# Both layer norms of a convolution, attention and expert kernel: the turn to tokens made by a centring matrix, the squares on ScalarE

## The edit

TensorE no longer transposes with the identity `IDN`; it multiplies by `CEN` (in each half, the identity less 1/64), so a turned token comes out centred. ScalarE squares each turned group from PSUM into `SQ` and then copies it to SBUF; VectorE keeps one sum and the scaling. `SQ` is one buffer: before ScalarE squares a group, it waits until VectorE has summed the group before. VectorE's sums of groups 2 and 3 of the first norm stand at key tiles 1 and 2.

```diff
-SUM_TILES = [None, None, 1, 5]
-STD_TILES = [None, None, 6, 10]
+SUM_TILES = [None, None, 1, 2]
+STD_TILES = [None, None, 4, 6]
...
-            def tokens(here, which, g):
+            def tokens(here, which, g, square_free):
                 act.wait_ge(*here.filled(key))
+                if square_free:
+                    act.wait_ge(*square_free)
...
+                for rows, end in parts:
+                    ins = act.activation(SQ[0:rows, 2 * at:2 * end, :],
+                                         here.area(key)[0:rows, at * P:end * P].rearrange("p (g c) -> p g c", c=C),
+                                         ACT.Square)
+                    at = end
+                ins.then_inc(squares.sem, 1)
                 ins = act.activation(UT[which][:, t:t + full, :], src[:, 0:full], ACT.Copy)
...
-                        tokens(here, 1, YT_TILES.index(k))
+                        tokens(here, 1, YT_TILES.index(k), ln1_sums.at(pair, YT_TILES.index(k)))
...
+            for half in HALVES:
+                link(dve.tensor_scalar(CEN[half, half], IDN[half, half], -1.0 / C, None, ALU.add))
...
-                    link(dve.tensor_reduce(out=st[:, 0], in_=u, axis=AX.X, op=ALU.add))
-                    link(dve.tensor_scalar(st[:, 3], st[:, 0], 1.0 / C, None, ALU.mult))
-                elif part == 1:
-                    link(dve.tensor_tensor(out=u, in0=u, in1=st[:, 3].unsqueeze(2).broadcast_to([P, 2 * m, C]),
-                                           op=ALU.subtract))
-                elif part == 2:
-                    link(dve.tensor_tensor(out=SQ[:, 0:2 * m, :], in0=u, in1=u, op=ALU.mult))
-                else:
-                    dve.tensor_reduce(out=st[:, 1], in_=SQ[:, 0:2 * m, :], axis=AX.X, op=ALU.add)\
-                        .then_inc(sums.sem, 1)
+            def norm_sums(squared, sums, g):
+                m = GROUPS[g][1]
+                dve.wait_ge(*squared)
+                dve.tensor_reduce(out=ST[:, g % 2, 1, 0:2 * m], in_=SQ[:, 0:2 * m, :], axis=AX.X, op=ALU.add)\
+                    .then_inc(sums.sem, 1)
...
-                        if 0 <= k - SUM_TILES[g] < 4:
-                            norm_part(here, 1, ln1_sums, g, k - SUM_TILES[g])
+                        if k == SUM_TILES[g]:
+                            norm_sums(squares.at(pair, g - 1), ln1_sums, g)
...
-                    for part in range(4):
-                        if j - 1 - part in LN2_SLOTS:
-                            norm_part(here, 2, ln2_sums, LN2_SLOTS[j - 1 - part], part)
+                    if j - 2 in LN2_SLOTS:
+                        norm_sums(squares.at(pair, 3 + LN2_SLOTS[j - 2]), ln2_sums, LN2_SLOTS[j - 2])
...
-                    ins = pe.transpose(here.area(key)[0:r, a * P:(a + 1) * P], Y[:, at:at + r], IDN[:, :])
+                    ins = pe.matmul(here.area(key)[0:r, a * P:(a + 1) * P], Y[:, at:at + r], CEN[:, :],
+                                    start=True, stop=True)
```

More of the change, by code:

```diff
@@ L186, in program @@
         IDH = sb("IDH", [P, P], F16)
+        CEN = sb("CEN", [P, P])
         AVG = sb("AVG", [P, P])
@@ L348, in program @@
         taps_done = signal("taps_done", PIECES, setup=FIRST_PIECES - PIECES)
+        squares = signal("squares", 2 * NG, setup=2)
         ln1_sums = signal("ln1_sums", NG)
@@ L548, in _ @@
             pool.memset(SEL[:, :], 0.0)
+            pool.memset(CEN[:, :], 0.0)
             pool.memset(NEG1[:, :], -1.0)
@@ L641, in front @@
                     ins.then_inc(*here.empty(key))
-            def tokens(here, which, g):
+            def tokens(here, which, g, square_free):
                 key, (t, m) = ({1: "yt", 2: "yt2"}[which], g), GROUPS[g]
                 act.wait_ge(*here.filled(key))
+                if square_free:
+                    act.wait_ge(*square_free)
                 src = here.area(key)[:, 0:m * P].rearrange("p (t c) -> p t c", c=P)
                 full = m if g < NG - 1 else m - 1
+                parts = [(P, full)] + ([(LAST, m)] if full < m else [])
+                at = 0
+                for rows, end in parts:
[4 more added lines that the diff above has]
+                ins.then_inc(squares.sem, 1)
                 ins = act.activation(UT[which][:, t:t + full, :], src[:, 0:full], ACT.Copy)
@@ L706, in back @@
                 for g in range(2):
-                    tokens(here, 1, g)
+                    tokens(here, 1, g, ln1_sums.at(pair, 1) if g else ln2_sums.at(here.pair, NG) if routing else None)
                 if routing:
@@ L782, in pair_of_images @@
                     if j in LN2_SLOTS and j >= SLOTS:
-                        tokens(here, 2, LN2_SLOTS[j])
+                        tokens(here, 2, LN2_SLOTS[j], ln2_sums.at(pair, LN2_SLOTS[j]))
                     if 0 <= j - COPY_LAG < SLOTS:
@@ L786, in pair_of_images @@
                     if j in LN2_SLOTS and j < SLOTS:
-                        tokens(here, 2, LN2_SLOTS[j])
+                        tokens(here, 2, LN2_SLOTS[j], ln2_sums.at(pair, LN2_SLOTS[j]) if LN2_SLOTS[j]
+                               else ln1_sums.at(pair, NG))
                     if here.span == "loop" and j in FRONT_SLOTS:
@@ L1000, in conv_residual, with norm_scale @@
                 ins.then_inc(*here.empty(key))
-            def norm_part(here, which, sums, g, part):
+            def norm_sums(squared, sums, g):
[3 more added lines that the diff above has]
+                    .then_inc(sums.sem, 1)
+            def norm_scale(here, which, std, pair, g):
                 t, m = GROUPS[g]
@@ L1006, in norm_part @@
                 st = ST[:, g % 2, :, 0:2 * m]
-                if part == 0:
-                    dve.wait_ge(*here.emptied(({1: "yt", 2: "yt2"}[which], g)))
-                    link(dve.tensor_reduce(out=st[:, 0], in_=u, axis=AX.X, op=ALU.add))
-                    link(dve.tensor_scalar(st[:, 3], st[:, 0], 1.0 / C, None, ALU.mult))
-                elif part == 1:
-                    link(dve.tensor_tensor(out=u, in0=u, in1=st[:, 3].unsqueeze(2).broadcast_to([P, 2 * m, C]),
-                                           op=ALU.subtract))
-                elif part == 2:
-                    link(dve.tensor_tensor(out=SQ[:, 0:2 * m, :], in0=u, in1=u, op=ALU.mult))
-                else:
-                    dve.tensor_reduce(out=st[:, 1], in_=SQ[:, 0:2 * m, :], axis=AX.X, op=ALU.add)\
-                        .then_inc(sums.sem, 1)
-            def norm_sums(here, which, sums, g):
-                for part in range(4):
[L1022 to L1027, removed]
+                dve.wait_ge(*here.emptied(({1: "yt", 2: "yt2"}[which], g)))
                 dve.wait_ge(*std.at(pair, g + 1))
@@ L1030, in norm_scale, with norm1_scale @@
                                          in1=st[:, 3].unsqueeze(2).broadcast_to([P, 2 * m, C]))
-            def norm1_scale(pair, g):
+            def norm1_scale(here, pair, g):
                 t, m = GROUPS[g]
-                link(norm_scale(1, ln1_std, pair, g))
+                link(norm_scale(here, 1, ln1_std, pair, g))
                 dve.memset(UN[1][:, 2 * t:2 * t + 2 * m, C - 1:C], 1.0).then_inc(un1_ready.sem, 1)
@@ L1078, in back, with squared @@
                 conv_residual(here, pair, 1)
[L1079 to L1083, removed]
+                def squared(g):
+                    return squares.first(g + 1) if before is None else squares.at(before, 3 + NG + g)
+                norm_sums(squared(0), ln1_sums, 0)
+                norm1_scale(here, pair, 0)
+                norm_sums(squared(1), ln1_sums, 1)
                 low_part(pair, 0)
                 conv_residual(here, pair, 2)
-                norm1_scale(pair, 1)
+                norm1_scale(here, pair, 1)
                 conv_residual(here, pair, 3)
@@ L1174, in pair_of_images @@
                     for g in (2, 3):
-                        if 0 <= k - SUM_TILES[g] < 4:
-                            norm_part(here, 1, ln1_sums, g, k - SUM_TILES[g])
+                        if k == SUM_TILES[g]:
+                            norm_sums(squares.at(pair, g - 1), ln1_sums, g)
                     if k in SCALE_TILES:
-                        norm1_scale(pair, SCALE_TILES.index(k))
+                        norm1_scale(here, pair, SCALE_TILES.index(k))
                     if k in SPLIT_TILES:
@@ L1207, in pair_of_images @@
                         den_reciprocal(here, (j - RECIP_LAG) // 4)
-                    for part in range(4):
-                        if j - 1 - part in LN2_SLOTS:
-                            norm_part(here, 2, ln2_sums, LN2_SLOTS[j - 1 - part], part)
+                    if j - 2 in LN2_SLOTS:
+                        norm_sums(squares.at(pair, 3 + LN2_SLOTS[j - 2]), ln2_sums, LN2_SLOTS[j - 2])
                     if j - 7 in LN2_SLOTS:
-                        norm_scale(2, ln2_std, pair, LN2_SLOTS[j - 7]).then_inc(un2_ready.sem, 1)
+                        norm_scale(here, 2, ln2_std, pair, LN2_SLOTS[j - 7]).then_inc(un2_ready.sem, 1)
                     if conv:
```

(8 more changed lines are left out.)

## What the kernel has to compute

```python
x = x + conv(_gn(x), ...)              # 16 images, 64 channels, 56x56
t = _to_tokens(x)                      # (16, 3136, 64)
t = t + attention(_ln_t(t), ...)       # linear attention, 16 heads of 64
t = t + experts(_ln_t(t), ...)         # top 8 tokens of each of 32 experts
# _ln_t(v) = (v - mean) / sqrt(var + 1e-5), over the 64 channels of a token
```

## Where the time went without the edit

| | |
|---|---|
| median of 3 runs | 3574.05 us |
| profiled execution, span | 3576.8 us |
| PE busy | 3179.5 us (89%), 16692 instructions |
| VectorE busy | 2819.0 us (79%), 3251 |
| ScalarE busy | 2126.5 us (59%), 2353 |
| GpSimd busy | 1523.8 us (43%), 1078 |
| granted TensorE clock | nine tenths or more of full speed in 37 of 40 slices |
| chain that ended last | PE 58%, DVE 21%, ACT 7%, issue 7%, DMA 5% |

### Profiler output for the unedited kernel

The page is one execution under the profiler, slowest core; times in us unless marked ns, Lnnn a source line. Parts: engine busy times, 40 slices in busy tenths (PEclk is TensorE's granted clock), DMA queues, the critical chain, the costliest instruction groups (busy, mean ns, idle before and its releaser), DMA issues.

```text
span 3576.8 us, 44335 instructions
## 1 busy us (share of the span) xinstructions
PE 3179.5 (89%) x16692; PEld 1443.7 (40%) x16692; DVE 2819.0 (79%) x3251; ACT 2126.5 (59%) x2353; POOL 1523.8 (43%) x1078
## 2 busy tenths in 40 slices
PE   3898989988899998989899888999889899899967
PEld 2443344433443335433344334433344333543324
DVE  5987878978787887878779787787878788756864
ACT  1167854777456864678547774468636786444540
POOL 1167612965048631676128651387415762210000
PEclk8999999999999999999999999999999999999987
DMA  1002640055200661026400453006510165203667
GB/s 54 19 1 70 140 102 28 1 116 132 74 19 10 148 136 46 1 61 139 112 28 0 103 130 80 28 1 137 136 48 19 25 144 125 52 1 80 143 159 271
DMA packets 69297, 278.73 MB, mean 78 GB/s; under 512 B 30845, under 2 KB 35485, under 8 KB 64221
## 3 DMA queue, kind: packets, MB, share of 16 engines
q1 hardware_dynamic: 69085, 275.89, 31.8%
HBM read 242.78 MB, written 33.05 MB: 77 GB/s over the span
## 4 chain that ended last, share of the span: by engine, by line
PE 58%; DVE 21%; ACT 7%; issue 7%; DMA 5%; SPq 1%; POOL 1%; DVEq 0%; ACTq 0%; POOLq 0%
PE ps_D L1561 11%; PE ps_C L1495 8%; DVE arena L959 6%; PE ps_E L1540 4%; PE ps_B L1480 4%; PE ps_A L1480 4%; PE ps_D L1495 4%; PE ps_E L1495 4%; DVE region L1130 3%; PE ps_D L1339 3%; DMA RB<-r_keep 3%; PE ps_B L1524 3%; DVE region L1121 3%; PE ps_A L1524 3%; PE ps_A L1358 2%
## 5 line engine op out<-in xcount | busy, mean ns | idle before, releaser
L585 POOL TENSOR_TENSOR arena<-arena,UHL 128x896 f32<-128x896 f32 x525 | 1096.5, 2091 | 416.3 <-ACT UHL L733 415.9
L1561 PE MATMUL ps_D<-region,small 128*128 128x448 f32 x1792 | 773.0, 556 | 62.8 <-DVE OS L1157 36.2
L741 ACT ACTIVATE ps_C<-RB 128x896 f32<-128x896 f32 x448 | 410.8, 917 | 265.0 <-DVE region L1130 198.6
L1130 DVE TENSOR_TENSOR region<-region,ps_C 128x896 f32<-128x896 f32 x448 | 484.5, 1081 | 80.6 <-ACT ps_C L741 78.7
L733 ACT ACTIVATE UHL<-arena,W8C 128x896 f32<-128x896 f32 x525 | 542.2, 1033 | 0.0
L564 POOL TENSOR_SCALAR ST<-ST 128x14 f32<-128x14 f32 x64 | 25.4, 398 | 1082.3 <-DVE ST L1017 1081.0
L1561 PEld LDWEIGHTS ps_D<-region,small 128*128 128x128 f32 x1792 | 320.0, 190 | 365.5 <-issue 241.2
L595 POOL TENSOR_TENSOR UA<-region,CS 128x128 f32<-128x128 f32 (+1 forms) x400 | 230.4, 578 | 363.2 <-PE ps_C L1495 315.1
L1495 PE MATMUL ps_C<-region,UA 128*128 128x512 f32 (+1 forms) x800 | 378.4, 595 | 0.4
L959 DVE SCALAR_TENSOR_TENSOR arena<-arena,W8C 128x448 f32<-128x448 f32 (+1 forms) x235 | 358.4, 1545 | 0.0
L759 ACT ACTIVATE region<-ps_A,NEG 128x1024 f32<-128x1024 f32 (+1 forms) x200 | 222.6, 1113 | 168.1 <-PE ps_A L1480 167.8
(11 more groups left out here) (309 smaller groups left out, 4848.3 us busy)
## 6 DMA issues: line engine op xcount, KB each, us to landing
RB<-r_keep SPq DMA_DIRECT2D x448, 448.0 KB, 5.7
arena<-x SPq DMA_DIRECT2D x8, 1568.0 KB, 6.5
t_keep<-Y SPq DMA_DIRECT2D x7, 1568.0 KB, 5.2
r_keep<-RR SPq DMA_DIRECT2D x448, 7.0 KB, 3.6
w_keep<-region SPq DMA_DIRECT2D x7, 784.0 KB, 5.6
arena<-w_keep SPq DMA_DIRECT2D x4, 784.0 KB, 9.5
arena<-L_ffn_weight SPq DMA_DIRECT2D x1, 2080.0 KB
CST<-cst SPq DMA_DIRECT2D x1, 1568.0 KB, 6.4
```

What stands on the lines that cost most here:

```text
L585: pool.tensor_tensor(out=X[:, cut], in0=X[:, cut], in1=PRODUCT[m % 3], op=ALU.add).then_inc(pool_taps.sem, 1)
L741: act.activation(here.area(key)[:, :].rearrange("p (c n) -> p c n", c=2)[:, :, 0:PIX], RB[:, cc].rearrange("p (c n) -> p c n", c=2), ACT.C ...
L1130: dve.tensor_tensor(out=q, in0=q, op=ALU.mult, in1=here.area(key)[:, :].rearrange("p (c n) -> p c n", c=2)[:, :, 0:PIX])\
L1561: ins = pe.matmul(here.area(key)[:, 0:PIX], MW[i][:, c, :], Q[s % 3][:, c, :], start=c == 0, stop=c == NCHUNK - 1)
```

## Forecast, written ahead of the run

TensorE was taken to lead, with 58% of the chain. Per pair 4.7 + 1.5 + 1 added less 2 + 2 + 1 saved gave 2.2 us, 18 us over eight pairs: 3592 us, slower, range 3558 to 3622.

## Timing with the edit

Run time stayed within half a per cent, down by 0.23%.

The kernel after takes 3565.47 us (median of 20 runs, 3554.64 to 3574.74), the kernel before 3571.93 us (20 runs, 3562.88 to 3581.81; the 3574.05 above was the median of its first three): ratio 0.9977, 95% interval 0.9968 to 0.9986. It is faster by a small but clear 6.5 us, where 3592 us was forecast.

The account below looks back on a forecast made before the run.

Parts of the forecast that it names:

- The seat of the gain: Query stage: VectorE's late output parts make TensorE wait 1.66 us; most of VectorE's removed work, over 3 us a group, is off-path.
- The first failed step: Query stage: 3.5 us saved at slots 31 and 47, 3 at 61; net about 2, 2 and 1 us.
- The cost at slot 69: Turn of slot 69: the longer turn and ScalarE's square cost 1 us there.
- the turn's price and the square's: Turns: seven tiles take 0.75 us more; ScalarE's square, about 0.92 us, holds the projection's bank longer.
- The second failed step: First key product waits on the single SQ: with two squares (0.92, 0.75) and the turn (0.75), about 4.7 us a pair.
- The turn: TensorE: a true f32 product goes through twice, so seven tiles take about 1.7 us instead of 0.95, 0.75 more.
- The back: Back of the convolution: products and squares push the first key tile about 1.5 us later.
- The strongest way to the other side: TensorE's late key-tile start is absorbed, every query-stage group returns 3.5 us: about 3545 us; chance 0.20 faster by over 0.2%.

## Afterwards

### Why the time fell a little where a rise was predicted

The main cause of the outcome is that two large effects nearly cancel. The change made on the second norm alone takes 3516.2 us, 55.5 faster than before; made on the first norm alone it takes 3608.4 us, 36.7 slower. The prediction had both effects, and got their sizes wrong, so that the sign of the small sum came out wrong (3592 us forecast with a range of 3558 to 3622, 3565.5 measured: inside the range, but on the other side of the kernel before).

**The seat of the gain was right.** It said that VectorE's removed steps count only in the query stage, where TensorE waits for output parts that VectorE does late. That wait fell from 36.2 to 5.5 us, and the whole query stage from 208.4 to 202.65 us, the mean of seven pairs, while VectorE lost 206 us of work in all. The gain isn't the square's alone: with the square put back on VectorE for the second norm alone the stage took 206.1 us instead of 202.5, and with all the old steps but the new turn 209.1 us. So moving the square is worth 3.6 us of 6.6 a pair, less what it costs on ScalarE, and the first sum, mean and subtraction 3.0.

**The first failed step: the net gain in the query stage.** It was put at 2 us in each of slots 31 and 47 and 1 at slot 61, 5 us a pair, less 1 at slot 69. Slot 31 gave nearly twice its 2 us: from slot 28's first projection to slot 44's the seven pairs took 57.0 us before and 53.1 after. Slot 47 gave about what it was put at: from slot 44's to slot 55's 40.6 became 38.8. Behind slot 55, where slot 61's turn lies, the stage took 0.4 us more, so slot 61 gave nothing where 1 was said. The whole stage, to the last output products, gave 5.75; 0.5 of it lies ahead of slot 28, where the norm has no part. The cost at slot 69 didn't come: its turn lies behind the last output products, in the stretch of the columns and the routing, whose shortest time is 35.3 us before and 35.2 after.

Two things in the step were wrong. It stacked the turn's price and the square's on TensorE. They overlap: the longer turn keeps TensorE busy while ScalarE works on. From slot 28 to slot 32 the turn alone costs nothing (15.2 us, as before), and turn and square together 0.85 us (16.04), about the square and not the 1.7 of both. TensorE's waits say the same: its wait for ScalarE's copy, 18.8 us before, fell to 6.5 with the longer turn alone and was 18.2 with the square added. And it took one row for all groups. VectorE's square of 2.00 us was read behind slot 31 and the same 3.5 us were put down as saved at slot 47, but there the square took 1.08 us:

```profile
882.92 1.08 DVE L1015 TENSOR_TENSOR SQ<-un 128x896 f32<-128x896 f32 x1
```

The four slots behind the turn gave 3.4 us at slot 31 (32 to 36, 15.75 to 12.32), where the stretch up to slot 44 gave 1.35 more, and 2.5 us at slot 47 (48 to 52, 14.79 to 12.32).

**The second failed step: the delay at the key tiles, right in mechanism and too large.** The chain was as written: one buffer of squares, a sum behind key tile 1's features, TensorE waiting for the bank. Its price was put at 4.7 us a pair and was 3.1 (from the first key projection to the first key product 5.84 us before, 8.93 after). The step added group 2's square, group 3's square and the longer turn to the wait. By the runs the turn alone costs 1.0 us there (5.84 to 6.82), where 0.75 was said, the squares without the wait another 0.15 (6.97 with a buffer of its own for group 3's squares), where 1.67 was said, and the wait 1.96 (8.93), where 2.3 was said. So the term that was mis-sized is the squares. They and the turn hardly moved ScalarE's second exponential: it starts 4.23 us after the first key projection instead of 3.93, since the turn no longer waits 1.03 us for VectorE and the first exponential comes 0.34 us sooner. The kernel with that buffer of its own took 3538.9 us.

**The turn was priced right, and is dear.** Seven tiles went from 0.95 to 1.78 us, 0.83 more where 0.75 was said. Put alone into the kernel before it costs 33 us. Where TensorE leads it is paid (+1.0 at the key start, +1.6 in the back), where VectorE is late it is mostly hidden (+0.7 in the query stage, out of 2.5 for three turns). The Trainium skill, "TensorE: Matmul & The Clock Gate", section "Terms", names the transpose mode as four times faster for FP32; this trace shows twice the instructions and 1.78 against 0.95 us, a factor of 1.9, so here the trace doesn't agree.

**The back** was put at +1.5 us a pair and gave 2.05 (31.20 to 33.25), and the turn alone makes 1.6 of it.

**The last pair.** From its queries to the end it took 311.9 us instead of 321.1; the change on the second norm alone does the same (310.4). Of these 9.2 us 6.8 lie ahead of VectorE's last output part (201.2 to 194.4), so they are the eighth pair's query stage, which the forecast had at the same 5 us as the others. Before, TensorE waited 4.98 us for an output part that stood behind VectorE's norm steps, and ran the sixteen products behind the wait mostly at half speed (granted 0.67 of full speed over their 10 us); after, it waited 2.23 us and stayed at full speed:

```profile
3442.12 9.22 PE L1561 MATMUL ps_D<-region,small 128*128 128x448 f32 x16 [4.98 <-DVE OS L1157]
...
3441.40:3451.40 10.00, 9.22 (x16) 4.19 (x16) 6.82 (x9) 1.84 (x2) 2.77 (x2) 0.67 0.00 0
```

```profile
3432.08 3.37 PE L1564 MATMUL ps_D<-region,small 128*128 128x448 f32 x8 [2.23 <-DVE OS L1160]
...
3429.70:3439.70 10.00, 7.05 (x17) 2.71 (x16) 5.88 (x6) 3.43 (x4) 2.79 (x2) 1.00 0.24 50
```

(The second line of each: window, length, busy of TensorE, its weight loads, VectorE, ScalarE and GpSimd, granted clock, DMA share, GB/s.) The clock doesn't explain the 6.8 us by itself: with the buffer of its own for group 3's squares the same stretch took 194.1 us at a granted clock of 0.98, which is what it was before. Behind the last output part 119.8 us became 117.5. Nothing hides the last group's steps on VectorE there, and from that output part to the last group's scaling they take 1.7 us less (9.9 to 8.2); the other 0.6 us stay open, the clock differs there too (0.74 and 0.80).

**What was left out.** The columns and routing, from the last output products to the first product of the back's sums, took 35.6 us instead of 36.75. Their shortest times are alike; the granted clock was 0.85 to 0.95 in five of the seven stretches of before and 0.95 in two of after, which makes nearly all of the difference. The key tiles took 0.65 us more on average, 1.7 us in each of three pairs in which the clock fell (see the last section).

The sum over the terms: 18 us were forecast. The query stages gave 47 us (40.3 in seven pairs and 6.8 in the eighth) instead of 40 (5 x 8). Slot 69 was to cost 8; the columns and the end, where its group is worked off, gave 8.0 and 2.3 instead, most of the 8.0 by the clock. The key start cost 25 instead of 38 (4.7 x 8), the back 14 instead of 12 (1.5 x 8), the key tiles 4.6 instead of nothing. With -0.2 us at the start that leads from +18 to the -14 of the two traces; over 20 runs each it is -6.5, so the parts without a mechanism are worth less than these two traces say. Errors of 7, 18 and 13 us on one side met 7 on the other, and the range reached 34 us down: that the time lies inside it doesn't say that the terms were right.

**The strongest way to the other side** that the prediction named was a key-tile delay taken up later and a full 3.5 us back from every query group. The first half is wrong: in the pairs in which the clock stayed up, the key tiles behind the delay take as long as before and none of it comes back. Of the second half the traces show a gain of 5.75 us a pair net of the turns; its 3545 us needs about 5.1 (3.6 a pair and the back's 1.5), while 3.5 from each of four groups would be 14. So its size came near and its terms did not.

### What to carry to other kernels

Work taken off an engine that isn't the bottleneck is worth what the bottleneck waits for it, stretch by stretch: here 206 us of VectorE gave 47 us in one stage and little elsewhere. Two prices on different engines must not be added where the first gives the second time to run. One row is one group: the same square took 2.00 us behind one slot and 1.08 behind the next. A single scratch buffer handed from a consumer back to a producer in a queue ahead of the bottleneck is worth a second copy: 2 KB a partition for one group's squares brought 26.6 us, 15.7 of them the wait itself and 4.8 the key tiles, where the clock no longer fell.

### What the runs showed of the hardware

A gap on TensorE at the key start can cost more than itself. After the wait of 2.3 us the granted clock stayed at full speed in four of the seven first pairs and fell in three, and in those the key tiles took 141.1 to 141.2 us instead of 139.5. The windows ahead of and behind the first key product of the first pair, after:

```profile
158.20:167.20 9.00, 5.77 (x35) 3.64 (x35) 5.11 (x6) 5.89 (x10) 0.00 (x0) 1.00 0.51 179
167.20:171.20 4.00, 4.00 (x14) 1.76 (x15) 1.82 (x2) 0.89 (x1) 0.35 (x1) 0.57 0.00 0
```

TensorE was busy 5.77 of 9.00 us, and then was granted 0.57 of full speed on average for 4 us, a mixture of 1.2 and 2.4 GHz. With the change on the first norm alone the same three pairs show it. With the buffer for group 3's squares, and in the kernel before, none does. What decides stays open. The same wait behind nearly the same work left the clock at full speed in the second pair of the kernel after (first two lines), and TensorE was less busy still ahead of the first pair's key product in the kernel before, where no such wait followed and the clock stayed up as well (last two lines):

```profile
579.80:588.80 9.00, 5.73 (x35) 3.61 (x35) 4.44 (x4) 5.89 (x10) 0.00 (x0) 1.00 0.52 180
588.80:592.80 4.00, 4.00 (x24) 2.33 (x25) 1.82 (x2) 2.53 (x3) 0.40 (x1) 1.00 0.00 0
...
155.50:164.50 9.00, 5.30 (x37) 2.97 (x37) 8.00 (x14) 6.01 (x8) 5.02 (x5) 1.00 0.20 57
164.50:168.50 4.00, 4.00 (x25) 2.33 (x25) 3.93 (x5) 2.69 (x3) 0.40 (x1) 1.00 0.65 273
```

VectorE's square of 896 elements from SBUF took 1.03 to 1.09 us wherever no instruction of GpSimd ran beside it, in the first norm and behind slots 47 and 61. Behind slot 31 of the first seven pairs it took 2.00 to 2.28 us in the kernel before and 2.34 us with the square put back into the changed kernels, and each of these, and no other, overlaps one of GpSimd's sums of 2.1 us, by 1.05 to 1.59 us. The two go together in every case; no run took GpSimd's work away.
